# Issuing the second expert's weight loads right behind the last pair's sum store

**Profiler page.** One profiled execution on the slowest core, in us unless ns is written; L12 is line 12 of the kernel. 1 busy time (PEld: TensorE's weight loads), 2 busy tenths in 40 slices (PEclk: granted clock), 3 DMA queues, 4 the chain that ended last, 5 costly groups with the idle time before them and its releaser, 6 DMA issues.

```text
span 434.7 us, 9132 instructions
## 1 busy us (share of the span) xinstructions
PE 394.8 (91%) x2958; PEld 334.2 (77%) x2959; DVE 274.1 (63%) x641; ACT 237.9 (55%) x442; POOL 204.9 (47%) x189
## 2 busy tenths in 40 slices
PE   7888798999999998657899999999999989999991
PEld 2655666778778766526899999999999989999980
DVE  2787859375586658885976646644458875664420
ACT  1697558365455664433657456544457765744430
POOL 4858467562733323234245254345453655534332
PEclk9897999899999999959999999999999999999997
DMA  7505443524620110775545542733325743223222
GB/s 233 155 2 128 112 113 80 128 75 102 157 48 29 56 51 26 241 204 179 216 132 131 152 62 57 225 50 49 48 48 144 218 133 61 48 30 57 24 28 27
DMA packets 25305, 44.11 MB, mean 101 GB/s; under 512 B 6417, under 2 KB 19857, under 8 KB 22609
## 3 DMA queue, kind: packets, MB, share of 16 engines
q0 software_dynamic: 8320, 14.99, 19.1%
q1 hardware_dynamic: 13440, 25.79, 18.8%
q10 hardware_dynamic: 3504, 2.83, 2.1%
HBM read 30.73 MB, written 12.86 MB: 100 GB/s over the span
## 4 chain that ended last, share of the span: by engine, by line
PE 65%; DMA 8%; DVE 8%; ACT 7%; issue 4%; POOL 2%; SPq 0%; ACTq 0%; DVEq 0%; POOLq 0%
PE ps_s L1890 21%; PE ps_t L1907 13%; PE ps_t L1910 7%; PE ps_t L1578 3%; DMA result<-big,rowtok 3%; PE ps_s L1528 2%; DMA big<-rows,gtok 2%; PE ps_a L1602 2%; PE ps_c L1872 2%; PE ps_c L1488 2%; PE ps_t L1575 2%; PE ps_a L1605 2%; PE ps_c L1602 2%; DMA KB<-qd 1%; PE ps_c L1605 1%
## 5 line engine op out<-in xcount | busy, mean ns | idle before, releaser
L638 POOL DMA_INDIRECT result<-big,rowtok x38 | 63.9, 1681 | 112.4 <-DMA result<-big,rowtok 65.2
L1890 PE MATMUL ps_s<-xgT,KB 128*128 128x256 f32 x912 | 110.8, 280 | 3.0 <-DVE xgT L1399 3.0
L1890 PEld LDWEIGHTS ps_s<-xgT,KB 128*128 128x128 f32 x912 | 108.5, 188 | 4.2 <-DVE xgT L1399 1.7
L1046 DVE TENSOR_REDUCE mx<-ps_s 128x4 f32<-128x616 f32 x64 | 48.4, 796 | 27.7 <-PE ps_s L1528 27.4
L703 ACT ACTIVATE big<-ps_t 128x512 f32<-128x512 f32 x80 | 45.5, 594 | 23.8 <-PE ps_t L1578 20.3
L1907 PE MATMUL ps_t<-KB,HTb 128*128 x160 | 56.9, 397 | 0.0
L606 POOL DMA_INDIRECT big<-rows,gtok x38 | 44.3, 1167 | 22.2 <-issue 10.1
L930 ACT ACTIVATE big<-ps_t,wrow 128x256 f32<-128x256 f32 x38 | 18.1, 476 | 65.6 <-PE ps_t L1910 65.6
L1907 PE MATMUL ps_t<-KB 128*128 x144 | 51.9, 403 | 0.0
L1415 DVE TENSOR_TENSOR HTb<-big,HTb 128x512 fp32r<-128x512 f32 x40 | 27.6, 693 | 31.4 <-ACT big L922 31.2
L922 ACT ACTIVATE big<-ps_s 128x512 f32<-128x512 f32 x76 | 45.4, 597 | 0.0
(11 more groups left out here) (246 smaller groups left out, 725.5 us busy)
## 6 DMA issues: line engine op xcount, KB each, us to landing
VP<-in_wexp SPq DMA_DIRECT2D x8, 1024.0 KB, 5.9
big<-in_wexp SPq DMA_DIRECT2D x8, 1024.0 KB, 5.2
qd<-big SPq DMA_DIRECT2D x24, 128.0 KB, 2.2
KB<-qd POOLq DMA_DIRECT2D x6, 512.0 KB, 5.4
result<-x SPq DMA_DIRECT2D x8, 256.0 KB, 3.2
rows<-xn SPq DMA_DIRECT2D x8, 256.0 KB, 3.2
KB<-qd POOLq DMA_DIRECT2D x6, 256.0 KB, 6.1
XS<-in_x ACTq DMA_DIRECT2D x1, 1024.0 KB, 5.3
```

The source lines that it names most:

```text
L638: pool.indirect_dma_start(out, bass.IndirectOffsetOnAxis(rowtok[:, u, h:h + 1], 0), ys[:, 2 * (u % 2) + h, :], None, compute_op=ALU.add).t ...
L1046: dve.tensor_reduce(mx[:, i, :, 2 * k:2 * k + 2].rearrange("p a b -> p b a"), ps_s[n % 2][:, :, 0:2 * KEYS].rearrange("p b (h k) -> p b h ...
L1890: last = mm(ps_s[j // 4][:, j // 2 % 2, (j % 2) * PAIR:(j % 2 + 1) * PAIR], w1[:, w, k, j * P:(j + 1) * P], xgT[:, u % 2, a, k, :], start= ...
```

**Starting point.**

- Time, median of 3 runs: 439.51 us (434.48 to 441.0)
- Profiled execution, its own time: 436.47 us
- Span of the profiled execution: 434.7 us
- Busy share PE / PEld / DVE / ACT / POOL: 91% / 77% / 63% / 55% / 47%
- Chain that ended last: PE 65%, DMA 8%, DVE 8%, ACT 7%, issue 4%, POOL 2%
- SPq L424 <- DVE x L1079 (waits of SyncE's queue): 21.3 us, 3 times
- SPq L426 <- ACT xn L825: 6.2 us, once

**Reference program.**

```python
x = x + xattn(layernorm(x), ctx, ctx, Wq, bq, Wk, bk, Wv, bv, Wo, bo)
...
xn = layernorm(x)
probs = softmax(xn @ router_w.T)
topk_vals, topk_idx = top_k(probs, 2)
for eid in range(8):
    w = sum(where(idx == eid, vals, 0), axis=-1)
    h = gelu(x_flat @ w1[eid].T)        # 256 -> 1024
    y = h @ w2[eid].T                   # 1024 -> 256
    out = out + w[:, None] * y
x = x + out
```

**Change tried.**

`load_expert(1)`, which was issued behind the three stores of softmax weights, is issued in the last step between the store of the last pair's sums and the wait for its norms. Its own waits are those of before: its first load waits until the first expert's first load has landed, its second until the first expert's second load has.

```diff
                 if has(-2):
                     sp.wait_ge(x1_made, 2 * (m - 1))
                     sp.dma_start(tiles_of(out, m - 2), x1[:, m % 2, :, :]).then_inc(x1_stored[m % 2], 16)
+                    if m == MACROS + 1:
+                        load_expert(1)
                     sp.wait_ge(xn2_made, 2 * (m - 1))
                     sp.dma_start(tiles_of(rows, m - 2)[:, :, 0:D], xn2[:, m % 2, :, :]).then_inc(xr_stored[m % 2], 16)
                 if has(4):
                     queries(m + 4)
             steps(step)
             for n, part in enumerate(PORTIONS):
                 sp.wait_ge(wts_made, n + 1)
                 sp.dma_start(rows[part.start * P:part.stop * P, D:D + 2].rearrange("(t p) c -> p t c", p=P),
                              wts[:, part, :], allow_slow_non_contiguous=True).then_inc(wts_stored, 16)
-            load_expert(1)
             for u in range(2):
                 sp.wait_ge(xg_loaded[u], 32)
```

**Outcome.** New time over old: 0.992, so faster.

| | before | after |
|---|---|---|
| Median of 18 runs each | 437.53 us (434.48 to 441.0) | 433.86 us (432.15 to 439.07) |
| Ratio to before, with its 95% interval | | 0.992 (0.9896 to 0.9943) |
| Span of the profiled execution | 434.7 us | 431.5 us |
| Mean granted clock of TensorE in it | 0.967 | 0.972 |

Ratios, and mean clocks over several runs, are taken over fast runs alone: a run more than 1.5% above the fastest of its kernel is left out. The changed kernel is faster by about 3.5 us, five times the 0.7 us that were forecast. The two spans differ by 3.2 us, but not at one place. The last pair's first sum, the last point that both programs reach by the same instructions, is added at 177.15 us before and at 174.88 us after. All readings from here on are therefore taken from that sum, "the mark".

A forecast was written before the change was run, and what follows sets the result against it. The prediction took a chain as the bound: VectorE's token numbers, GpSimd's gather, TensorE waiting. Gathers 0.4 to 1 us faster, stores' 1 us delay about fitting slack, summed to about -0.7 us; forecast 438.6 us, range 434.4 to 441.4.

The forecast's parts named there:

- the sum: Whole kernel: the forecast's terms add to about -0.7 us, 0.2% of the time, less than the spread of the runs.
- stays within 2%: Whole kernel: the time changes by no more than 2% either way, chance 0.97.
- The first gather waits for the token numbers and not for the stores: Between attention and first expert's matmuls: GpSimd's first gather, at 192.90 us, is released by VectorE's token numbers, not stores.
- The stores land later: Norms and softmax weights, behind part of the 2 MB: delayed an estimated 1 us, which about fits the slack.
- The loads move ahead and the norms' store is issued no later: End of attention: second expert's second load goes near 182.5 us, ahead of the norms' store at 184.96.
- The gathers fall from 3.58 us towards 3.2, 0.4 to 1 us gained: First pair's gathers, run alone: fall from 3.58 us towards the 3.2 us median or a little under, gaining 0.4 to 1 us.
- The weights gain nothing by being early: Second expert's weights: needed only after 204 us, so their early arrival gains nothing.
- The strongest way to the other side: Before the first gather: 2 MB hold small stores back 3 us or more, the gather waits for them; about 441 us.

**Why the prediction was wrong.**

The main cause of the measured gain is that the second expert's 2 MB of loads no longer run beside the gathers of the first pair's rows. With the weights loaded early and, unused, once more at the old place, the kernel took 436.15 us and was level with the kernel before (ratio 1.0007, 0.9968 to 1.0046), while the change alone took 0.992 and, measured again, 0.9926 of the time before. The gain has two parts: the rows arrive some 1.5 us earlier, and in the traces TensorE's clock no longer falls behind a late arrival, which costs some 2 us each time. The prediction named the first part, priced the change at 0.7 us, and left out the second. The change was worth 3.3 to 3.7 us (436.08 - 432.74 and 437.53 - 433.86), and the time of 433.86 us lies below the range of 434.4 to 441.4. Part of that miss is the base and not the mechanism: the forecast starts from 439.51 us, the median of three runs, and over 18 runs the kernel before took 437.53, 2.0 us less. Also, 438.6 us is 0.9 below 439.51, while the sum says 0.7. The change stays within 2%, as was forecast.

- **"The first gather waits for the token numbers and not for the stores": nearly right.** In the kernel before it starts 15.75 us behind the last pair's first sum. In the changed kernel it starts 16.01 and 15.85 us behind it, in one trace released by the last store of softmax weights, in the other by the token numbers. The stores land later, as was forecast (6.7 us instead of 2.5 for the norms), and the last of them 15.0 us behind the same sum (184.50 + 5.40 - 174.88) instead of 13.7 (190.8 - 177.15), which uses up its slack of some 1.3 us (GpSimd began to issue at 192.07) almost exactly. The price is 0.1 to 0.3 us.
- **"The loads move ahead and the norms' store is issued no later": right.** The second load was issued at 180.20 us, and the norms' store at 182.69, which is 7.81 us behind the last pair's first sum, exactly as in the kernel before (184.96 - 177.15).
- **"The gathers fall from 3.58 us towards 3.2, 0.4 to 1 us gained": this step failed, by its size.** The direction was right. But the 3.58 us came from one execution, and were taken for the kernel's usual wait. In a second trace of the unchanged kernel the same gather, issued at the same point, took 5.44 us, with the weights loaded twice 4.27, and with TensorE's idle time filled by extra matmuls 4.48; with no load beside it, in the changed kernel, 2.68 and 2.69. So the first trace had the best case of the four. The second load landed 2.9, 5.1, 3.6 and 3.8 us behind that gather's start in these four, and the gather 0.4 to 0.7 us behind the load each time: how late the load lands is what varies, and the gather varies with it. From the last pair's first sum to the first expert's matmuls it is 22.96, 24.83 and 23.66 us in the three traces with loads beside the first gathers and no extra matmuls (the unchanged kernel twice, and the weights loaded twice), mean 23.8, and 22.49 and 22.18 in the changed kernel's two, mean 22.3. That is 1.5 us. The Trainium skill, "DMA: Bandwidth & Descriptors", section "Issuing engines are not separate DMA queues", says that transfers of SyncE, ScalarE and GpSimd run on the same 16 engines and interleave. The traces agree, with 2.7 us for the gather alone and 3.6 to 5.4 beside SyncE's loads.
- **A term was left out: TensorE's clock.** The prediction counted the wait for the rows, and not what the wait does to the matmuls behind it. In the second trace of the unchanged kernel TensorE did nothing from 196.3 to 201.6 us but 0.67 us of turning rows, and its granted clock was 0.5 (1.2 GHz) for 6.8 us while the first expert's matmuls ran. It fell in the same place with the weights loaded twice, where 24 matmuls took 5.49 us; in the changed kernel they took 3.1 at a clock of 1.0. From the first matmuls to the end it is 236.4 and 236.6 us in the two executions where it fell, and 234.1 to 234.8 in the five where it stayed up there (the first trace before, the changed kernel twice, and both kernels with extra matmuls): about 2 us for one fall. In two of the three traces with loads beside the first gathers and no extra matmuls it fell, in neither of the changed kernel's. The Trainium skill, "TensorE: Matmul & The Clock Gate", section "Loop structure matters more than you think", tells of a transfer wait after which the matmul runs cold. The traces agree, with 5.49 us for 24 matmuls against 3.1.
- **The sum.** 1.5 us for the rows and two thirds of 2 us for the clock make 2.8 us; the difference of the traces' means from the last pair's first sum to the end, 259.7 and 256.6 us, is 3.1. Both are estimates from three traces and two, and account for most of the 3.3 to 3.7 us measured. That a fall costs about 2 us is shown by traces. How often it happens is not: the granted clocks of the runs on one chip, 0.9682 on average in 29 runs of the kernel before and 0.9719 in 10 of the changed one, would fit a fall of 6.8 us in about half of them, but they also hold what the clock does in the attention, and ten other runs of the kernel before average 0.9668. Filling TensorE's idle time by extra matmuls in the kernel before kept the clock up in its trace although the gather was slow (4.48 us), and the time went to 0.9977 (0.9946 to 1.0009), which agrees with the clock's part and does not prove it by itself.
- **"The weights gain nothing by being early": right.** In the kernel before, the second expert's loads landed at 194.7 and 197.3 us, and ScalarE, which splits the weights first, came to them at 204.20 and 212.06, with no wait for a load in its rows. Nor is a later load safe in itself: with the loads put behind the first pair's gathers no wait of ScalarE for them appears, but the second pair's gather took 7.30 us beside them, the clock fell there, and the kernel took 436.26 us, ratio 0.9993 (0.9953 to 1.0033).
- **The strongest way to the other side, stores held back by 3 us or more, did not come.** The first gather's start moved by 0.3 us at most.

**What to carry to other kernels.**

A load that is not urgent should not run beside a small gather that TensorE waits for: put it into a stretch where nobody waits for a transfer, even if stores behind it land later, as long as those have slack. Moved to just behind the first pair's gathers, the same loads cost as much beside the next pair's (ratio 0.9993). Price a wait in front of a long run of matmuls as the wait plus what a fall of the clock behind it costs, here 2 us on top of 1.5. And where the spread between executions (434 to 441 us here) is larger than the expected gain, one trace's duration of a contended transfer is a sample, not the price.

**What the runs showed of the hardware that was not expected.**

- The same gather, at the same point of the same program, beside the same loads, landed in 3.58 us in one execution and in 5.44 in another. The second 1 MB load in front of it took 9.5 us to land in the one and 11.6 in the other, and the gather landed 0.6 and 0.4 us behind it. In the second execution the DMA engines were on average only 0.31 to 0.46 busy from 196 to 199 us, and 9 of the 126 packets there were of SyncE's queue, so the last stretch was not a wait for the engines' total rate. That a gather ends only behind the load is not a rule here: with the loads issued behind the first gathers, the second pair's gather landed at 202.1 us and the load beside it at 204.0.
- The clock fell although the idle time was broken by 0.67 us of turning rows, and it fell after the rows had landed. TensorE had been idle for 3.1 us (second trace of the kernel before) and 2.1 us (weights loaded twice) ahead of the turning, and 1.5 us behind it. With at most 0.42 us ahead and 1.5 us behind, in the changed kernel's two traces, and with 0.72 and 1.5 us in the first trace of the kernel before, it stayed at 1.0.
- The last pair's first sum, which lies ahead of the change, came anywhere between 173.50 and 178.69 us, a spread larger than the whole effect of the change. It goes with the clock's falls in the attention: over the first 100 us the mean granted clock was 0.98 in the execution with the earliest sum and 0.91 in the one with the latest.
